# A decoder kernel: the first head pairs of the second attention prepared inside the first attention

### What is the reference?

```python
# first attention: rotary, 4 heads of 128, o = softmax(q k^T) v, then o @ o_w.T
x = _layernorm(x + _L0_attn_ref(x, L0_attn_q_w, L0_attn_q_b, L0_attn_kv_w, L0_attn_kv_b, L0_attn_o_w), axis=-1)
# second attention: q = x, k = v = ctx, split along the token axis into 8 "heads" of 64 rows
def _L0_xattn_ref(q, k, v, gamma):
    qk = jnp.einsum('bhdq,bhdl->bhql', qh, kh) * scale
    sm = jax.nn.softmax(qk, axis=-1)
    ret = jnp.einsum('bhql,bhdl->bhdq', sm, vh)
    return gamma * ret
x = _layernorm(x + _L0_xattn_ref(x, ctx_2048, ctx_2048, L0_xattn_gamma), axis=-1)
x = _layernorm(x + _L0_ffn_ref(x, L0_ffn_w_gate, L0_ffn_w_up, L0_ffn_w_down), axis=-1)
# layer 1: causal attention, memory attention, fp4 feed-forward, each normed the same way
```

### What does the change do?

The tiles of the pairs of heads and their semaphores become an object of their own, placed over memory of the first attention that is free after its last projection (its weights and its input tile). The queue engine loads pairs 0 and 1 at the end of its part of the first attention, GpSimd splits them after its last low part there. The last batch's norm moves into the second attention: VectorE takes its statistics at (pair, tile) (0, 3), (0, 5), (0, 7), (1, 0), its variance at (1, 1), and scales at (3, 0), (3, 2), (3, 5), (3, 7); GpSimd takes the root after splitting pair 2. Engines go from stage to stage when X is summed, where they waited for it to be normalised; TensorE waits for that only before its first two groups of transposes, and the queue engine waits for the last batch to be normalised before it loads pair 12. Statistics tiles are allocated for the whole kernel, in two sets that stages use in turn. The clearing of semaphores moves from GpSimd to the queue engine in all later stages but the ternary one. The split of pair g is unchanged in its operations.

```diff
 class Past:
     def over(self, eng):
-        eng.wait_ge(self.normed, B * NT)
+        eng.wait_ge(self.norm.summed, B * NT)
-    def clear(self, pool, variance):
-        pool.wait_ge(variance, 1)
+    def clear(self, eng, variance, n=1):
+        eng.wait_ge(variance, n)
         for sem in self.sems:
-            pool.sem_clear(sem)
+            eng.sem_clear(sem)
...
 def rope_attention(...)
         wT = m.sbuf("wT", [P, 2, NF, 2, D], F32R)
+        xt = m.sbuf("xt", [P, NF, S])
...
         @block.sync
+            sp.wait_ge(norm.normed, NT)
+            sp.wait_ge(qk_ready, B * NQ)
+            pairs.load(sp, 0)
+            pairs.load(sp, 1)
...
         @block.gpsimd
                 low(b, NQ - 1)
-            norm.root(pool, B - 1)
+            pairs.stack(pool, 0)
+            pairs.stack(pool, 1)
...
         @block.vector
-            for t in range(NT):
-                norm.statistics(dve, B - 1, t)
-            norm.variance(dve, B - 1)
-            norm.scale(dve, B - 1)
...
+class HeadPairs:
+    SCALE = 64 ** -0.5
+    def __init__(self, nc, names, ctx_in, X):
+        m = self.m = Memory(nc, None, names, "pairs")
+        self.start = -(-nc.sbuf_base // 32) * 32
+        def place(name, n, dt):
+            return nc.alloc_sbuf_tensor_at(f"pairs_{name}", [P, 2, 2, D], dt, offset=self.start + n * 4 * 4 * D)
+        self.xd, self.cd = place("xd", 0, F32), place("cd", 1, F32)
+        self.xS, self.cH, self.cL = place("xS", 2, F32R), place("cH", 3, F32R), place("cL", 4, F32R)
...
+    def load(self, sp, g):
+        b, pair = divmod(g, NT)
+        for half in range(2):
+            for h in range(2):
+                to, at = slice(64 * half, 64 * half + 64), slice(64 * h, 64 * h + 64)
+                sp.dma_start(self.xd[to, g % 2, h], self.X[at, b, pair, :]).then_inc(self.loaded[g % 2], 16)
+                sp.dma_start(self.cd[to, g % 2, h],
+                             self.ctx_in[b, pair * P + 64 * h:pair * P + 64 * h + 64]).then_inc(self.loaded[g % 2], 16)
+    def stack(self, pool, g):
+        xd, cd, xS, cH, cL = (tile[:, g % 2] for tile in (self.xd, self.cd, self.xS, self.cH, self.cL))
+        pool.wait_ge(self.loaded[g % 2], 128 * (g // 2 + 1))
+        pool.tensor_scalar(cH, cd, 1.0, 1.0, ALU.mult, ALU.mult).then_inc(self.high_c, 1)
+        pool.tensor_scalar(xd, xd, self.SCALE, 1.0, ALU.mult, ALU.mult).then_inc(self.scaled_x, 1)
...
+        pool.tensor_scalar(xS, xd, 1.0, 1.0, ALU.mult, ALU.mult).then_inc(self.high_x, 1)
...
+        pool.tensor_tensor(cL, cd, cH.bitcast(F32), ALU.subtract).then_inc(self.low_c, 1)
...
+        pool.tensor_tensor(xS[64:P], xd[64:P], xS[64:P].bitcast(F32), ALU.subtract).then_inc(self.stacked, 1)
+        pool.wait_ge(self.stacked, g + 1)

 def head_attention(...)
+    PAST_STATISTICS_AT = ((0, 3), (0, 5), (0, 7), (1, 0))
+    PAST_SCALE_AT = ((3, 0), (3, 2), (3, 5), (3, 7))
+    CLEAR_AT = PAIRS - NT + 1
...
         @block.sync
             for g in range(PAIRS):
                 if g >= 2:
-                    sp.wait_ge(stacked, g - 1)
...
+                    sp.wait_ge(pairs.stacked, g - 1)
+                    if g == PAIRS - NT:
+                        sp.wait_ge(past.norm.normed, B * NT)
+                    pairs.load(sp, g)
+                if g == CLEAR_AT:
+                    past.clear(sp, norm.var_ready, 3)
...
         @block.gpsimd
             def stack(g):
+                pool.wait_ge(scores_ready, (g - 1) * TILES)
+                pairs.stack(pool, g)
...
-            stack(0)
-            stack(1)
             for g in range(PAIRS):
                 if g + 2 < PAIRS:
                     stack(g + 2)
+                if g == 0:
+                    past.norm.root(pool, B - 1)
                 add(g)
-                if g == 1:
-                    past.clear(pool, norm.var_ready)
...
         @block.vector
                 g, k = divmod(n, TILES)
+                if (g, k) in PAST_STATISTICS_AT:
+                    past.norm.statistics(dve, B - 1, PAST_STATISTICS_AT.index((g, k)))
+                if (g, k) == (1, 1):
+                    past.norm.variance(dve, B - 1)
+                if (g, k) in PAST_SCALE_AT:
+                    past.norm.scale(dve, B - 1, (PAST_SCALE_AT.index((g, k)),))
...
         @block.tensor
-            past.over(pe)
...
                     if k == 0:
-                        pe.wait_ge(stacked, g + 1)
+                        pe.wait_ge(pairs.stacked, g + 1)
...
                     if t >= 2:
                         pe.wait_ge(*kept(t - 2))
+                    else:
+                        past.over(pe)
...
 causal_attention, queue engine:
+                if G == NF + 5:
+                    past.clear(sp, norm.var_ready)
 causal_attention, GpSimd:
-                if G == NF + 3:
-                    past.clear(pool, norm.var_ready)
 memory_attention, queue engine:
+                if s == 6:
+                    past.clear(sp, norm.var_ready)
 memory_attention, GpSimd:
-                if s == 2:
-                    past.clear(pool, norm.var_ready)
 fp4_ffn, queue engine:
+            past.clear(sp, norm.var_ready)
 fp4_ffn, GpSimd:
-                if n == NI + 5:
-                    past.clear(pool, norm.var_ready)
```

More of the change, by code:

```diff
@@ L37, in __init__, with sbuf @@
         self.nc, self.tiles, self.names, self.stage, self.sems = nc, tiles, names, stage, []
-    def sbuf(self, name, shape, dt=F32):
-        return self.tiles.enter_context(self.nc.sbuf_tensor(f"{self.stage}_{name}", shape, dt))
+    def sbuf(self, name, shape, dt=F32, side="left"):
+        return self.tiles.enter_context(self.nc.sbuf_tensor(f"{self.stage}_{name}", shape, dt, side=side))
     def sem(self, name):
@@ L47, with __init__ @@
 class Past:
-    def __init__(self, normed, names, sems):
-        self.normed, self.names, self.sems = normed, names, sems
+    def __init__(self, norm, names, sems):
+        self.norm, self.names, self.sems = norm, names, sems
     def over(self, eng):
-        eng.wait_ge(self.normed, B * NT)
-    def clear(self, pool, variance):
-        pool.wait_ge(variance, 1)
+        eng.wait_ge(self.norm.summed, B * NT)
+    def clear(self, eng, variance, n=1):
+        eng.wait_ge(variance, n)
         for sem in self.sems:
-            pool.sem_clear(sem)
+            eng.sem_clear(sem)
+class NormTiles:
+    def __init__(self, nc, ctx, n):
+        self.stats = ctx.enter_context(nc.sbuf_tensor(f"norm{n}_stats", [P, NT, 6], F32))
+        self.mean_var = ctx.enter_context(nc.sbuf_tensor(f"norm{n}_mean_var", [P, NT, 2], F32))
+        self.var = ctx.enter_context(nc.sbuf_tensor(f"norm{n}_var_eps", [P, NT], F32))
+        self.rstd = ctx.enter_context(nc.sbuf_tensor(f"norm{n}_rstd", [P, NT], F32))
+        self.power = ctx.enter_context(nc.sbuf_tensor(f"norm{n}_power", [P, NT], F32))
 def transpose_tiles(pe, bank, source, ident, tiles=4):
@@ L117, with __init__ @@
 class Norm:
[L120 to L126, removed]
+    def __init__(self, m, X, tiles):
+        self.X, self.stats, self.mean_var = X, tiles.stats, tiles.mean_var
+        self.var, self.rstd, self.power = tiles.var, tiles.rstd, tiles.power
         self.power_set, self.summed, self.measured, self.averaged, self.var_ready, self.rstd_ready, self.normed = (
@@ L193, in root @@
         wait_tile(pool, self.var_ready, b, t)
-        pool.tensor_tensor(self.rstd[:, i:i + 1], self.var[:, i:i + 1], self.power[:], ALU.pow).then_inc(self.rstd_ready, 1)
+        pool.tensor_tensor(self.rstd[:, i:i + 1], self.var[:, i:i + 1], self.power[:, 0:1], ALU.pow).then_inc(self.rstd_ready, 1)
     def scale(self, dve, b, t):
@@ L207, in rows, with rope_attention @@
     return ap.rearrange("(t p) n -> p t n", p=P)
-def rope_attention(nc, block, names, x_in, xT_in, qk_wT, v_w, o_wT, qk_bias, qk_bias_turned, v_bias, cos, sin, X, banks, ident):
+def rope_attention(nc, block, names, pairs, x_in, xT_in, qk_wT, v_w, o_wT, qk_bias, qk_bias_turned, v_bias, cos, sin, X, norm_tiles, banks, ident):
     NQ = 2 * NF
@@ L224, in rope_attention @@
         sinT = m.sbuf("sinT", [P, 2, S])
-        xt = m.sbuf("xt", [P, NF, S])
         xT = m.sbuf("xT", [P, 2, NF, S], F32R)
@@ L235, in rope_attention @@
         inverse = m.sbuf("inverse", [P, NT])
-        norm = Norm(m, X)
+        norm = Norm(m, X, norm_tiles)
         w_raw = (xt, X[:, 0])
@@ L544, in _ @@
                                   lambda a, k: v[:, a, k], NT).then_inc(out_ready, 1)
-        return Past(norm.normed, names, m.sems)
+        return Past(norm, names, m.sems)
 class TernaryWeights:
@@ L560, in __init__ @@
         m = self.m = Memory(nc, ctx, names, "weights")
[L561 to L567, removed]
+        self.raw = [m.sbuf(f"raw{w}", [P, 4, self.CHUNK], side="right") for w in range(2)]
+        self.first = m.sbuf("first", [P, self.CHUNK], BF16, side="right")
+        self.sums = m.sbuf("sums", [P, 3, 8], side="right")
+        self.sums2 = m.sbuf("sums2", [P, 3], side="right")
```

(64 more changed lines are left out.)

### What does the profiler show before the change?

How to read it: one execution, slowest core, us unless ns; L and a number is a source line. 1 busy time by engine, 2 the same in 40 slices (tenths; PEclk the granted TensorE clock), 3 DMA queues, 4 the chain that set the end, 5 groups by cost and what they waited for, 6 DMA issues and landing times. The chain is left out here.

```text
span 1864.8 us, 26347 instructions
## 1 busy us (share of the span) xinstructions
PE 1622.4 (87%) x8780; PEld 1143.6 (61%) x8812; DVE 1306.6 (70%) x2366; ACT 938.4 (50%) x1932; POOL 676.8 (36%) x634
## 2 busy tenths in 40 slices
PE   7999958899856799996589989999869989999995
PEld 5788845555524456565466656566637767677774
DVE  6476645666858899995467476685847979876674
ACT  3232215776655566654356456464625545655552
POOL 4044406676512232331222122221303215555563
PEclk9999988999978899998899989999889989999998
DMA  6200017533020000000512112121114110000000
GB/s 203 69 23 1 0 42 204 162 113 98 17 92 1 1 1 1 1 1 3 162 40 72 49 46 69 34 69 52 52 44 143 58 34 1 1 23 1 24 23 23
DMA packets 66848, 95.71 MB, mean 51 GB/s; under 512 B 12176, under 2 KB 28688, under 8 KB 66716
## 3 DMA queue, kind: packets, MB, share of 16 engines
q1 hardware_dynamic: 58460, 80.40, 13.9%
q0 software_dynamic: 6144, 12.60, 2.5%
q10 hardware_dynamic: 2112, 1.05, 0.2%
HBM read 56.25 MB, written 4.19 MB: 32 GB/s over the span
## 5 line engine op out<-in xcount | busy, mean ns | idle before, releaser
L2560 PE MATMUL bank<-fp_xT,fp_weights_values 128*128 128x512 f32 x704 | 186.8, 405 | 12.4 <-DVE fp_gate L2460 10.9
L1477 ACT ACTIVATE causal_probs<-bank,causal_neg 128x512 f32<-128x512 f32 (+3 forms) x256 | 134.1, 530 | 116.5 <-DVE causal_neg L1569 74.1
L2560 PEld LDWEIGHTS bank<-fp_xT,fp_weights_values 128*128 128x128 f32 x704 | 132.0, 192 | 55.1 <-DVE fp_gate L2460 18.0
L774 DVE TENSOR_REDUCE heads_neg<-bank 128x1 f32<-128x512 f32 x128 | 87.2, 681 | 76.6 <-PE bank L820 76.3
L744 ACT ACTIVATE heads_probs<-bank,heads_neg 128x512 f32<-128x512 f32 x128 | 88.1, 689 | 102.6 <-DVE heads_neg L774 102.5
L2585 PE MATMUL bank<-fp_wd,fp_hT 128*128 128x512 f32 x528 | 133.3, 393 | 5.3 <-DVE X L2482 3.5
L1368 POOL DMA_DIRECT2D causal_qS<-causal_qk x96 | 48.1, 509 | 230.6 <-DVE causal_qk L1527 230.6
L2469 DVE SCALAR_TENSOR_TENSOR fp_up<-bank,fp_weights_scales,fp_up 128x512 f32<-128x512 f32 x132 | 99.1, 751 | 44.3 <-ACT fp_up L2366 37.4
L922 POOL TENSOR_TENSOR ternary_z<-ternary_z 128x1024 f32<-128x1024 f32 x16 | 37.7, 2356 | 217.7 <-DVE ternary_z L1069 217.7
L2585 PEld LDWEIGHTS bank<-fp_wd,fp_hT 128*128 128x128 f32 x528 | 98.5, 188 | 29.5 <-issue 7.7
L1165 PE MATMUL bank<-weights_raw,ternary_qT 128*128 128x512 bf16 x433 | 107.8, 396 | 7.2 <-ACT weights_raw L611 3.6
(11 more groups left out here) (276 smaller groups left out, 4146.1 us busy)
## 6 DMA issues: line engine op xcount, KB each, us to landing
heads_xd<-X SPq DMA_DIRECT2D x64, 128.0 KB, 2.7
heads_cd<-in_ctx SPq DMA_DIRECT2D x64, 128.0 KB, 2.8
causal_qS<-causal_qk SPq DMA_DIRECT2D x96, 64.0 KB, 2.8
causal_qS<-causal_qk POOLq DMA_DIRECT2D x96, 64.0 KB, 2.5
causal_kS<-causal_qk SPq DMA_DIRECT2D x96, 64.0 KB, 2.6
causal_kS<-causal_qk POOLq DMA_DIRECT2D x96, 64.0 KB, 2.5
X<-in_x SPq DMA_DIRECT2D x4, 1024.0 KB, 6.8
heads_cT<-in_ctxT SPq DMA_DIRECT2D x4, 1024.0 KB, 5.6
```

Of the source, the lines that this page charges most:

```text
L774: dve.tensor_reduce(neg[:, g % 2, k:k + 1], banks[n % 3][:], AX, ALU.max, negate=True).then_inc(neg_ready, 1)
L1477: act.activation(probs_of(i)[:, h + one], view[:, one], ACT.Exp, bias=neg[:, G % 2, at:at + 1], accum_out=total[:, G % 2, at:at + 1]).then ...
L2560: last = pe.matmul(banks[4 + g][:], values[:, g, n % NI, of], xT[:, part, g], start=part == 0, stop=part == 1)
```

### What were the times without the change?

| | |
|---|---|
| median of 3 runs | 1864.46 us (1863.8 to 1865.15) |
| the profiled execution: own time | 1866.64 us |
| its span, first to last instruction | 1864.8 us |
| granted TensorE clock, mean | 0.943 |
| busy: TensorE / VectorE / ScalarE / GpSimd | 87% / 70% / 50% / 36% |

### What was expected?

The prediction took only the hand-over from first to second attention to bound the kernel where the change acts. Its terms, -21.0 - 2.4 + 2.5 + 1 = -19.9 us, gave 1844.5 us, range 1840 to 1850.

### What happened to the run time?

Run time went down by 1.7%.

The kernel after the change took 1832.45 us (1831.85 to 1833.39, four runs), the kernel before 1864.79 us beside it: ratio 0.9828, 95% interval 0.9811 to 0.9845. That is 32.3 us faster; I had forecast 19.9 us. The profiled executions are 34.3 us apart in their spans, as the one before, 1866.64 us, was 1.85 above its median.

The account below looks back on a forecast made before the run.

Parts of the forecast that it names:

- nothing but the hand-over from the first attention to the second bounds the kernel: Where the change acts, only this hand-over was said to limit time; first maximum at about 264.8 us, 21.0 us earlier.
- the other stages' clearing at zero: Clearing of semaphores in the stages other than the second attention was counted as zero us.
- the hole on GpSimd: Second attention, 326.4 to 329.2 us: unexplained 2.8 us left by the clearing, scores waiting 2.57 us; 2.4 us expected back.
- GpSimd beside VectorE: GpSimd working beside VectorE, together with the third pair's copies close behind 2 MB of loads, was to cost about 1 us.
- My own way to a slower kernel: Splits and copies double VectorE's 15 us ending the first attention, third pair 10 us late: about 1869 us; slower, chance 0.01.
- the pairs ready ahead of time: Both first pairs landed by 238 us and split until about 249, well before the last sum of X at 261.7.
- gamma's load: Issued after the last sum, 2.5 us plus 0.3 for the scaled identity, it was to hold the second attention's first maximum.
- The norm's own price inside the second attention: Last batch's statistics and scaling on VectorE there: 2 us for statistics plus 0.5 for scaling, 2.5 in the sum.

### Why was the prediction wrong?

The change made the kernel 32.3 us faster, from 1864.8 to 1832.45; I had forecast 19.9, that is 1844.5, in a range from 1840 to 1850. The direction held, the sum did not.

**The main cause of the measured outcome is three separate gains, of which the forecast had sized one.** With the later hand-overs and the clearing put back as they were, and only the part between the first and second attention left, the kernel took 1853.65 us: that part is worth 11.8, the clearing taken away from the start of the second attention included. Letting stages start on summed tiles instead of normalised ones at the later hand-overs is worth 9.9 (1842.34 with it undone). Taking the other clearing off GpSimd is worth 11.3, by the difference of these two kernels; the rows tie 6.0 of it to places where GpSimd cleared, and most of the rest is a granted clock that was lower elsewhere in the causal stage.

**Failed: "nothing but the hand-over from the first attention to the second bounds the kernel", the later hand-overs left out of the sum.** The diff changes one wait in a helper that every stage calls, and I read it only at the place that the change is about. In the trace of the kernel before, TensorE's first transposes of the causal, memory and fp4 stages wait 3.33, 5.14 and 3.32 us for a scaling of X; after it they wait 0.84, 0.78 and 0.84 us for the sum. With the wait put back the 3.33, 5.14 and 3.32 return exactly, and 9.9 us of the time. At the ternary stage nothing was won: the lead of the kernel after is 12.7 us at the last product of the second attention and 12.5 at the last sum of the ternary stage.

**Failed: the other stages' clearing at zero.** At the old place in the causal stage GpSimd waited for the variance, cleared, and only then took the root; the root came 4.4 us late, VectorE waited 2.95 us for it and TensorE 3.2 for VectorE. Then TensorE ran at a granted clock of 0.57 for 8 us, where the kernel after has 1.00, which made 2.5 us into 4.7. (0.57 is the mean of a stretch mostly at 1.2 GHz, with some at 2.4.) In the fp4 stage the clearing pushed GpSimd's work beside VectorE's scaling of four tiles, 4.18 us instead of 2.89, and cost 1.3. The memory stage was indeed free. In the second attention the forecast, 2.4 us for the hole on GpSimd, was nearly right: between the products of pairs 0 and 2 the lead grew by 2.85. The hole of 2.77 us that I had called unexplained is the clearing of 52 semaphores: the trace has their clears from 325.12 to 329.10 us, one every 0.08 us, and those of the first 1.3 us ran beside GpSimd's sum of X.

**Failed: GpSimd beside VectorE at part of 1 us.** The last attention got 10.5 us longer, from a last sum at 260.9 to 271.4. With the copies early but the splits late its last part, from the first of the four v tiles on, took 28.0 us as in the kernel before, and 38.0 with both early: GpSimd's splits cost 10.0, the copies nothing, and 0.5 us was there ahead of this part. VectorE's rows show which of its operations suffer: those that read two tiles in SBUF (0.69 us alone) took 1.07 to 1.50, and the scaling of X (0.54 alone) took 1.26 to 2.61, while the sum read from PSUM stayed at 0.67 to 0.69. Each of the four scalings ended 0.27 or 0.28 us after the GpSimd operation beside it, whether that took 1.36 us or 2.66. The four v tiles hang on these in turn, v before scaling before the next v, and eight stretched operations add up to 8.0 us. TensorE stood still for 6.6 us behind them and then ran at a granted clock of 0.57 for 8 us, which makes the other 2. The Trainium skill says this in "SBUF — State Buffer", section "SBUF: two separate sides": VectorE in a two-port mode or with two SBUF inputs and GpSimd take one pair of ports as an exclusive lock for a whole instruction, and the other one blocks. The trace agrees, with 0.54 against 2.61 us, and also with its word that DMA does not share those ports: beside the copies alone the operations kept 0.69 and 0.54. Which of the two cases the scaling falls under, with its one tile read, no run here shows. My own way to a slower kernel began with splits and copies that double VectorE's 15 us of work there; 10.0 of those 15 us came true, and the sum had priced them at part of 1. Its second half did not come: TensorE never waited for the third pair.

**Right, and worth little: the pairs ready ahead of time, with gamma's load as the next wait.** From the last sum to the first maximum I had 21.0 us less; it was 21.2. But with copies and splits both back in the second attention the kernel took 1836.59 us, 4.1 more than with the change, and with only the splits late 1832.38, no different. The early work removes a wait of 16.8 us and returns most of it as the longer first attention. The rest of the gain at this place is the norm of the last batch, 6.9 us of it, that no longer stands ahead of the copies, and the clearing. The norm's own price inside the second attention was smaller than the 2.5 forecast: the lead shrank by 1.0 us from the first maximum to the product of pair 0 and was steady at 12.6 from pair 2 to pair 13.

**How the errors add.** By the two traces, the lead at the product of pair 0 is 9.75 us where the forecast had 17.5 (21.0 less 2.5 less 1): 7.75 less. Against it stand 0.45 more at pair 2 for the clearing, 10.0 for the three later hand-overs, 4.7 for the held root with the clock behind it, 1.3 for the fp4 stage, and 5.7 in stretches of the later stages with neither a hand-over nor a clearing, 2.5 of them near 980 us. That makes 14.4 us more than forecast and is the whole 34.3 us of the traces. The medians are 32.3 us apart; nearly all of the difference is the profiled execution of the kernel before, 1.85 us above its median.

**Open.** A stretch of the causal stage near 980 us, ahead of any clearing there, is at a clock of 0.57 in the kernel before and with either or both later parts put back, and at 1.00 in the kernel after and with late splits or late copies; it is worth 2.5 us. TensorE's wait just ahead of it is 1.39 us in the trace before and after alike. No experiment isolated it. So part of the price of clearing and of the hand-overs is the clock's and not theirs; where it fell in one place it often rose in another.

### What carries over to other kernels?

When a diff changes a helper, list its callers and read the wait at each in the trace; the place that the change is named after may be the smaller part. Before moving work of GpSimd beside a stage, look at the VectorE operations there: here those that read two SBUF tiles or scale in place were held until about the end of the GpSimd operation, in a chain each time, while the sums that read PSUM kept their 0.67 to 0.69 us. And look for housekeeping, such as clears, between a result and the engine that hands it on: here its cost was the waits of others, and it showed as idle time that no busy row explains.

### What did the hardware show that I had not expected?

- VectorE's scaling of a 128x512 tile took 2.61 us beside a GpSimd operation of 2.66 us, and 0.54 us without it.
- Clearing 52 semaphores took GpSimd 4.0 us, 2.77 of them with the engine idle; clearing 57 took 4.3. The queue engine did the same work with no root behind it held up.
- A stall of TensorE of 3.2 us was followed by 8 us at a mean clock of 0.57; with the wait at 0.7 us the same work ran at 1.00. The clock nearly doubled the price of the held root, from 2.5 to 4.7 us.
- A wait of 1.39 us was followed by a stretch at 0.57 in one kernel and at 1.00 in another.
